# A two-part graph network on one core: the edge pass's step reordered, with most destination terms gathered ahead

**Profiler page.** One profiled execution on the slowest core, in us unless ns is written; L12 is line 12 of the kernel. 1 busy time (PEld: TensorE's weight loads), 2 busy tenths in 40 slices (PEclk: granted clock), 3 DMA queues, 4 the chain that ended last, 5 costly groups with the idle time before them and its releaser, 6 DMA issues. The chain is left out here.

```text
span 2730.6 us, 30357 instructions
## 1 busy us (share of the span) xinstructions
PE 2178.5 (80%) x9258; PEld 1202.9 (44%) x9259; DVE 1403.3 (51%) x3828; ACT 721.6 (26%) x2149; POOL 609.2 (22%) x669
## 2 busy tenths in 40 slices
PE   2358888865766677777777765999989999999999
PEld 1323333333544455554554432444454444644445
DVE  5756666645675665665666654878871010100000
ACT  0223333324444444444444442110000010100000
POOL 4100000036655454645465500000000000000000
PEclk9689999986887877876878787999989999999999
DMA  5043333344444353434344413322222222333332
GB/s 151 8 164 121 119 126 119 127 155 121 115 118 131 88 139 102 136 103 123 104 135 112 117 64 105 97 77 88 86 59 89 85 86 87 87 110 103 116 104 78
DMA packets 249430, 290.33 MB, mean 106 GB/s; under 512 B 53217, under 2 KB 212134, under 8 KB 248998
## 3 DMA queue, kind: packets, MB, share of 16 engines
q1 hardware_dynamic: 195166, 181.12, 21.8%
q0 software_dynamic: 24192, 67.12, 9.6%
q10 hardware_dynamic: 29896, 39.99, 4.1%
HBM read 201.20 MB, written 86.96 MB: 106 GB/s over the span
## 5 line engine op out<-in xcount | busy, mean ns | idle before, releaser
L1902 PE MATMUL PS<-a_sb,y_sb 128*128 128x512 f16 (+2 forms) x4320 | 874.4, 363 | 43.4 <-DVE y_sb L1978 30.8
L1078 POOL DMA_INDIRECT work<-feat_tab,idx_ring x504 | 543.8, 1079 | 434.2 <-ACT idx_ring L1136 292.1
L1902 PEld LDWEIGHTS PS<-a_sb,y_sb 128*128 128x128 bf16 (+1 forms) x4320 | 407.8, 98 | 509.7 <-issue 69.7
L1266 PE MATMUL PS<-work,stg 128*128 128x260 f32 x1008 | 377.0, 540 | 165.4 <-ACT work L1128 115.8
L244 PE MATMUL PS<-side 128*128 128x512 f16 x940 | 259.1, 398 | 148.3 <-ACT side L252 118.1
L1266 PEld LDWEIGHTS PS<-work,stg 128*128 128x128 f32 x1008 | 263.6, 270 | 232.3 <-issue 174.6
L1128 ACT ACTIVATE work<-work 128x64 f32<-128x64 f32 x1344 | 329.4, 334 | 12.3 <-issue 12.3
L234 DVE TENSOR_SCALAR side<-iota_c,col_t 128x512 f16<-128x512 f16 x940 | 330.0, 351 | 0.0
L233 DVE TENSOR_SCALAR side<-iota_c,rel 128x128 f16<-128x128 f16 x940 | 242.5, 258 | 131.1 <-PE PS L244 127.2
L252 ACT ACTIVATE side<-PS 128x512 f16<-128x512 f32 x235 | 136.9, 596 | 456.8 <-PE PS L244 350.3
L1992 DVE TENSOR_TENSOR mean<-PS,rdeg 128x1024 f32<-128x1024 f32 (+1 forms) x24 | 27.2, 1134 | 416.0 <-PE PS L1902 415.7
(11 more groups left out here) (246 smaller groups left out, 1631.9 us busy)
## 6 DMA issues: line engine op xcount, KB each, us to landing
a_sb<-a_tab SPq DMA_DIRECT2D x126, 640.0 KB, 4.4
feat_tab<-stg ACTq DMA_DIRECT2D x120, 260.0 KB, 2.1
a_tab<-side SPq DMA_DIRECT2D x235, 128.0 KB, 1.7
stg<-dst_tab SPq DMA_DIRECT2D x42, 384.0 KB
work<-feat_tab,idx_ring POOLq DMA_INDIRECT x504
h_tab<-outs SPq DMA_DIRECT2D x42, 130.0 KB
h_tab<-outs SPq DMA_DIRECT2D x1, 4160.0 KB, 15.8
stg<-h_tab SPq DMA_DIRECT2D x8, 520.0 KB
```

The source lines that it names most:

```text
L1078: pool.indirect_dma_start(out=ring[:, s, 0:FE], out_offset=None, in_=feat_tab[:, :], in_offset=bass.IndirectOffsetOnAxis(ap=idx_ring[:, s: ...
L1266: mm = pe.matmul(PS[:, OUTS[j], 0:EXT], onehot[:, t, :], ring[:, j * U + t, 0:EXT], start=(t == 0), stop=(t == U - 1), skip_group_check=True)
L1902: mm = pe.matmul(SUMS(ug, n)[:, f, :], y_sb[l % 2][0:rows_of, kb, s, f * P:(f + 1) * P], a_sb[0:rows_of, load % SLOTS, kb % KB, 0:n], star ...
```

**Timings so far.**

| what | us |
|---|---|
| time, median of 3 runs | 2749.13 (2746.25 to 2751.57) |
| the profiled execution, its own time | 2732.65 |
| its span | 2730.6 |
| busy in the span: PE, DVE, ACT, POOL | 2178.5, 1403.3, 721.6, 609.2 |
| 150 to 550 us, feature stage (400 us): PE, DVE, ACT, POOL | 317.7, 265.4, 144.3, 22.2 |
| 650 to 1450 us, edge pass (800 us): PE, DVE, ACT, POOL | 584.5, 509.3, 361.7, 442.8 |
| 2000 to 2730 us, aggregation layers (730 us): PE | 712.4 |

**Computes.**

```python
feat_all = einsum('ni,rhid->rnhd', relu(layernorm(x)), conv_weights)
feat_src = feat_all[edge_type, src]
el = sum(feat_src * attn_l[edge_type], -1)
er = sum(feat_all[edge_type, dst] * attn_r[edge_type], -1)
e  = leaky_relu(el + er, 0.2)
alpha = exp(e - segment_max(e)[dst]);  alpha /= segment_sum(alpha)[dst]
h = segment_sum(alpha[..., None] * feat_src, dst) + h_bias
x = x + h
...                      # second layer: three times
agg = segment_sum(h[src], dst) / deg
h = relu(agg @ W_agg[l] + h @ W_self[l] + b_hid[l])
```

**Patch.**

- For the first 26 of the 42 steps er is no longer made by one-hot products. POOL gathers it in the feature stage from er_tab, tile by tile, into a buffer er_all (312 indirect DMAs of 128 rows of 4 numbers), by indices made with the edge data. The remaining 16 steps make it as before, but the er products stand at the end of PE's step and the selection at the end of DVE's.
- The small el copies of the feature stage go from POOL to ACT.
- DVE scales the first quarter of a step's rows, not the third, at the end of the step before; ACT scales the second quarter at the end of the step before and the third at the start of the step.
- PE's two count-table products are taken apart: the first stands between the first and second quarter sums, the second between the second and third.
- POOL's gathers read the indices from the full table by constant offsets and wait on the quarter sums themselves, without ACT's copies of indices. The orders of SyncE's loads and of the code building on DVE follow.

```diff
@@ -49,6 +49,7 @@
 TURNS = -(-E // (P * TB))
 TURNS_SORTED = -(-(E + ADDED * N) // (P * TB))
 SUBS = TURNS * G
+ER_SUBS = 26
 CT, CR = 7, 4
 T = CT * P
...
         idx_ring = sb("idx_ring", [P, TB], I32)
+        eidx_i, er_all = sb("eidx_i", [P, ER_SUBS * U], I32), sb("er_all", [P, ER_SUBS * U, H])
 
...
                                 continue
+                            if c0 == 0:
+                                n = ER_SUBS * U
+                                e.link(dve.scalar_tensor_tensor(eidx_i[:, :], got[:, 0:n], float(R), typ_t[:, 0:n],
+                                                                ALU.mult, ALU.add))
                             at = c0 * P
                             while at < c1 * P:
                                 sub = at // U
...
-                for q in range(4 * NBLK):
-                    b, r, slot = q // 4, 2 * (q % 4), q % 2
-                    if q >= 2:
-                        pool.wait_ge(s_fs[slot], 16 * (q // 2))
-                    pool.tensor_copy(fout[:, slot, :, F:FE],
-                                     elr[:, b, 0, r * H:(r + 2) * H].rearrange("p (r h) -> p r h", r=2)).then_inc(s_el, 1)
+                with when(pool, 3):
+                    for g in range(ER_SUBS):
+                        if g >= 2:
+                            pool.wait_ge(s_eg[g % 2], 16 * U * (g // 2))
+                        for t in range(g * U, (g + 1) * U):
+                            pool.indirect_dma_start(
+                                out=er_all[:, t, :], out_offset=None, in_=er_tab.rearrange("n (r h) -> (n r) h", h=H),
+                                in_offset=bass.IndirectOffsetOnAxis(ap=eidx_i[:, t:t + 1], axis=0)
+                            ).then_inc(s_eg[g % 2], 16)
                 for slot in range(2):
                     pool.wait_ge(s_fs[slot], 16 * 2 * NBLK)
...
+                def gather(s, sem_, idx):
+                    pool.indirect_dma_start(
+                        out=ring[:, s, 0:FE], out_offset=None, in_=feat_tab[:, :],
+                        in_offset=bass.IndirectOffsetOnAxis(ap=idx, axis=0)).then_inc(sem_, 16)
 
                 with when(pool, 3):
                     for s in range(SUBS):
-                        gather(s // G, s % G)
+                        i, j = at(s)
+                        for q in range(NQT):
+                            if s >= G:
+                                pool.wait_ge(s_gat, num(i, j, NQT, q + 1 - (G - 1) * NQT))
+                            for u in range(q * QT, (q + 1) * QT):
+                                gather(j * U + u, s_ga[j * NQT + q], fidx_i[:, s * U + u:s * U + u + 1])
...
                             act.wait_ge(s_fs[slot], 16 * (q // 2))
                         act.activation(fout[:, slot, :, 0:F], PS[:, cc, :].rearrange("p (r f) -> p r f", r=2), ACT.Copy
                                        ).then_inc(s_fe, 1)
-                        act.wait_ge(s_fe, q + 1)
-                        act.wait_ge(s_el, q + 1)
+                        act.copy(fout[:, slot, :, F:FE],
+                                 elr[:, b, 0, 2 * cc * H:(2 * cc + 2) * H].rearrange("p (r h) -> p r h", r=2)
+                                 ).then_inc(s_fe, 1)
+                        act.wait_ge(s_fe, 2 * q + 2)
                         act.dma_start(feat_tab[0:PADSRC * R, :].rearrange("(n r) f -> n r f", r=R)[
                             b * P:(b + 1) * P, 2 * cc:2 * cc + 2, :], fout[:, slot, :, :]).then_inc(s_fs[slot], 16)
                         for _ in range(BLOCK_W[b] // 4 + (cc < BLOCK_W[b] % 4)):
...
 
-                def scale(i, j, q):
-                    for u in range(QT):
+                def scale(i, j, q, half):
+                    for u in range(half * QT // 2, (half + 1) * QT // 2):
                         s = j * U + q * QT + u
                         for h in range(H):
                             a = ring[:, s, h * D:(h + 1) * D]
                             ins = act.activation(a, a, ACT.Copy, scale=ring[:, s, F + h:F + h + 1])
-                    ins.then_inc(s_sa, 1)
+                    if half:
+                        ins.then_inc(s_sa, 1)
 
                 def index(i, j, q):
 
...
@@ -1141,22 +1173,22 @@
                     act.activation(outs[:, j, 0:EXT], PS[:, OUTS[j], 0:EXT], ACT.Copy).then_inc(s_ev, 1)
 
                 def step(i, j, last=False):
-                    act.wait_ge(s_ex, num(i, j, 1, 2))
-                    scale(i, j, 0)
-                    if j:
-                        keep(i, j - 1)
-                        index(i, j - 1, NQT - 1)
-                    scale(i, j, 1)
-                    index(i, j, 0)
+                    nxt = after(i, j, 1)
+                    for half in range(2):
+                        scale(i, j, 2, half)
                     for k in range(W2):
                         window_act(act, window_no(i, j, k), *window_pair(i, j, k), BBS[0])
-                    index(i, j, 1)
+                    if not isinstance(i, int):
+                        for q in range(NQT):
+                            index(i, j, q)
                     if not last:
                         act.wait_ge(s_rs, num(i, j, 2, 2))
-                        weigh(*after(i, j, 1))
-                    if j == G - 1:
-                        keep(i, j)
-                        index(i, j, NQT - 1)
+                        weigh(*nxt)
+                    keep(i, j)
+                    if not last:
+                        act.wait_ge(s_ex, num(*nxt, 1, 2))
+                        for half in range(2):
+                            scale(*nxt, 1, half)
 
                 def turned(c):
                     act.wait_ge(s_t2, c + 1)
...
@@ -1254,8 +1295,8 @@
 
                 def quarter_sum(i, j, q):
                     pe.wait_ge(s_oh, num(i, j, NQT, q + 1))
-                    if q < NQT - 1:
-                        pe.wait_ge(s_sa, num(i, j, NQT - 1, q + 1))
+                    if q:
+                        pe.wait_ge(s_sa, num(i, j, NQT - 1, q))
                     else:
                         pe.wait_ge(s_sd, num(i, j, 1, 1))
                     if q == 0:
...
+                    w = window_no(i, j, k)
+                    window_pe(pe, w, window_pair(i, j, k)[0], BBS[0], w + 2)
+
                 def step(i, j, last=False):
                     nxt, then = after(i, j, 1), after(i, j, 2)
                     if not last:
...
                     quarter_sum(i, j, 0)
                     if not last:
                         turn_ends(*nxt)
-                        if not (isinstance(i, int) and i * G + j + 2 >= SUBS):
-                            er_of(*then)
+                    add_window(i, j, 0)
                     quarter_sum(i, j, 1)
-                    for k in range(W2):
-                        if k == W2 - 1:
-                            if not last:
-                                turn_carries(*nxt)
-                            old_row(i, j)
-                        w = window_no(i, j, k)
-                        window_pe(pe, w, window_pair(i, j, k)[0], BBS[0], w + 2)
+                    if not last:
+                        turn_carries(*nxt)
+                    old_row(i, j)
+                    add_window(i, j, 1)
                     quarter_sum(i, j, 2)
                     pe.wait_ge(s_rs, num(i, j, 2, 2))
                     settle(pe, i)
@@ -1291,6 +1332,8 @@
                               skip_group_check=True).then_inc(s_grp, 1)
                     if not last:
                         turn_back(*nxt)
+                    if er_turn(*then):
+                        er_of(er_turn(*then))
 
                 def part(c):
...
@@ -1375,14 +1421,17 @@
 
                 CHAIN = 12
 
-                def score(i, j):
+                def score(i, j, o):
                     for q in range(NQT):
                         dve.wait_ge(s_ga[j * NQT + q], i * (16 * QT) + 16 * QT)
-                    dve.wait_ge(s_sel, num(i, j, 1, 2))
+                    if o is None:
+                        er = er_all[:, (i * G + j) * U:(i * G + j + 1) * U, :]
+                    else:
+                        dve.wait_ge(s_sel, num(*o, 1, 2))
+                        er = by_head(er_sel[:, j, :]).rearrange("p h t -> p t h")
                     c = Chain(dve, s_kc, num(i, j, CHAIN, 0))
                     c.link(dve.tensor_tensor(by_head(sc[:, :]).rearrange("p h t -> p t h"),
-                                             ring[:, j * U:(j + 1) * U, F:FE],
-                                             by_head(er_sel[:, j, :]).rearrange("p h t -> p t h"), ALU.add))
+                                             ring[:, j * U:(j + 1) * U, F:FE], er, ALU.add))
                     dve.scalar_tensor_tensor(sc[:, :], sc[:, :], SLOPE, sc[:, :], ALU.mult, ALU.max).then_inc(s_c1, 1)
 
                 def scan(i, j):
...
@@ -1439,40 +1488,40 @@
 
                 def scale(i, j):
                     dve.wait_ge(s_ex, num(i, j, 1, 2))
```

(150 more changed lines are left out.)

19 lines of the change are left out of this document (5 added, 14 removed).

**After the run.** Slower: a run takes 9.3% more time than it did.

The changed kernel takes 3007.9 us (median of 10 runs, 3000.6 to 3012.7) against 2752.4 us before (10 runs): the ratio is 1.093, 95% interval 1.091 to 1.095. The profiled execution took 3005.4 us, its span is 3003.5 us.

The account below looks back on a forecast made before the run. Pool, or DVE's chain, was to bound 26 edge steps at some 16.8 us in place of PE's 20.8 us chain. Savings of 26 x 4.0 + 16 x 2 = 136 us, less 20 us, gave 2635 us, range 2580 to 2700 us.

Parts of the forecast that it names:

- the overlap: Feature stage: 312 er gathers need 432 us, Pool has about 448 us until its first feature gather; they just fit.
- The edge steps without er products: Edge pass, 26 steps: 20.8 us falls to some 16.8 us each, 4.0 us saved, with the 2.87 us of er gone.
- The step that was read for the forecast: Edge pass before the change: a step of about 20.8 us, no engine full, a chain through PE.
- The floor of 16.8 us: The 26 edge steps: Pool's twelve gathers and issue (16.6 us) or DVE's chain (about 16 us) set some 16.8 us.
- Hiding the second count-table product behind a quarter sum: PE's edge step: a quarter sum between the two count-table products hides the second one's 1.27 us wait.
- The 16 steps that keep the er products: Edge pass: er moves behind the last transpose, its selection (about 1.6 us) precedes the scores; about 2 us net saved each.
- The strongest way to the slower side: Feature stage: gathers of 1.7 us beside busy DVE need 624 us, edge pass 176 us late, about 2810 us; slower 0.07.

**Why the prediction was wrong.**

**Main cause.** POOL's 312 er gathers, issued back to back for 412 us in the feature stage, slowed that stage to about a quarter (PE was busy for 19.7 us in 100 in place of 80.7), because ACT and DVE waited for results of PE; in one turn the result came 26.5 us after its modelled end. The first feature gather, with which the edge pass begins, came at 950 us in place of 590. Without the gathers, all else of the change kept, the kernel took 2659.7 us in place of 3007.9, with the first feature gather at 598.6 us.

**The step that failed** was the overlap: the forecast put 432 us of er gathers into 448 us in which POOL was idle, and put their cost for PE, and for ACT and DVE that wait for PE, at nothing. The fit itself was right (412 us), but the feature stage beside them took some 350 us longer. I took work on an engine that is idle as free for the others. I did ask what a busy DVE does to POOL; what POOL's stream does to PE I did not ask. The DMA engines were busy for 0.12 of that stretch, against 0.34 in the kernel before, so the DMA engines' bandwidth is not what ran out.

**What in the stream does it.** The loss falls as the stream gets breaks. With 144 gathers (er for 12 steps), against a first feature gather at 598.6 us without any:

| 144 gathers, POOL issues one every | first feature gather, us | stage lost, us | kernel, us |
|---|---|---|---|
| 1.27 us, unbroken | 745.1 | 146 | 2871.4 |
| 1.50 us, a small memset between | 633.0 | 34 | 2784.4 |
| 1.63 us, at most two not landed | 600.4 | 2 | 2714.9 |
| 3.0 us, each waits for the last to land | 599.1 | 1 | 2718.4 |

It is not the number of gathers nor what they move, which are the same in all four. But the runs differ in what fills the break as well as in the pace, so neither is shown to decide alone; and 312 unbroken gathers at a mean of 1.32 us lost 1.13 us each, more than the 144 at 1.27 us with 1.02 us each, so the mean pace is not the whole measure.

The size of the rows is not it: 312 gathers of 128-byte rows gave 3004.5 us and a first feature gather at 950.5 us. Nor is a busy POOL as such: 312 memsets in their place gave 2725.7 us, by slowing DVE's instructions instead. That PE's updates come late is shown by the records: in one turn of the stage ACT's eviction began 26.5 us after the modelled end of the products that it needed, and 0.03 us after the recorded update for them. The Trainium skill ("Perfetto Trace Analysis", Tensor Engine Instruction) says that the profiler estimates a matmul's end from its size and does not observe it. So whether the matmuls ended late or only their updates came late is not told by these rows, and what inside the chip holds them is not either. One more trait of the records bears on it: from 160 to 555 us, 62 of the 66 recorded updates of PE stand within 0.05 us of a grid of 0.70 us, those of ACT on none, and in the kernel before PE's stand on none. So PE's updates come out in fixed slots there, with 14 gaps of over 10 us between them; what sets the slots stays open.

**The edge steps without er products.** The forecast was 20.8 to 16.8 us a step, 26 x 4.0 = 104 us. Measured from the first to the 26th scaling by DVE: 589.9 us before, 485.9 after, 104.0 us less in 25 steps. The saving was right; its working only in part. The step that was read for the forecast was a short one: these steps took 23.6 us on average before and 19.4 after. The floor of 16.8 us, which POOL's gathers were to set, was not reached: in these 486 us the gathers and their issue took 407 us of POOL. Hiding the second count-table product behind a quarter sum, which was to save 1.27 us, did not work everywhere: in one step it waited 5.03 us, because the first one's eviction began 7.5 us after that product was over, when POOL had just finished a run of gathers. That this is the hold of the feature stage in small, in the stretches between POOL's pauses, fits the rows; no run tests it.

**The 16 steps that keep the er products** were to save 2 us each, 32 us. They cost 37 us: 368.2 us before, 405.3 us after. The change puts the selection, which needs the er products, ahead of the next scores and so ahead of the first quarter sum. In a step shown by the timeline the products were over at 1696.7 us, the selection began at 1704.07 us, 1.5 us after POOL's last gather of a run, and PE idled 9.46 us. From 1450 to 1850 us such waits of the selection add up to 102.8 us in 15 steps. I had priced that path by its instructions' durations alone. How much of it is the new order and how much the late results of PE, no run separates.

**The sum.** By the traces of the two kernels: up to the first scaling 630.3 to 973.1 us, +343; the edge pass 958.1 to 891.1 us, -67 (-104 + 37); the rest 1142.2 to 1139.3 us, -3. That is the +273 us between the spans. The strongest way to the slower side had been named, a start of the edge pass 176 us late, but by another mechanism (slow gathers); the gathers were fast, 1.01 us each, and it was the others that were slow.

**What the trace of before had hinted.** In the edge step that the forecast rests on, POOL's last gather of a run ends at 1011.48 us and the count-table product at 1011.55 us. Its eviction starts only at 1012.83 us:

```profile
1010.07 1.48 PE L244 MATMUL PS<-side 128*128 128x512 f16 x4
...
1010.53 0.95 POOL L1078 DMA_INDIRECT work<-feat_tab,idx_ring  x1 [0.30 <-issue]
...
1012.83 0.60 ACT L252 ACTIVATE side<-PS 128x512 f16<-128x512 f32 x1 [8.11 <-PE PS L244]
```

In the feature stage of that kernel, where POOL does almost nothing, ACT's eviction came 0.24 us after such a product. The waits of the kernel before (650 to 1550 us) also held two rows on results of PE whose end the profile puts down to no instruction:

```profile
DVE tsel L1369 <- remote: 88.2, 19, 6.3
ACT side L252 <- remote: 82.5, 10, 8.5
```

**What to carry to other kernels.**

Before work is moved to an idle POOL, look in the trace at how the engines that will run beside it fare where POOL does that work already: a wait of "remote", or an eviction that starts microseconds after its matmul, beside a run of gathers, can be a price that no busy share shows. A long stream of indirect DMAs beside work that lives on PE's semaphores is worth breaking up; here 144 gathers at one every 1.63 us, with at most two that have not landed, cost the stage 2 us in all, and at one every 1.27 us, unbroken, 1 us each. And before an operation that waits on another engine is put ahead of the chain that sets the step, its wait should be priced, and not its duration alone.

**What the runs showed of the hardware that was not expected.**

- Unbroken gathers of POOL, one every 1.32 us on average, brought PE's busy time from 80.7 to 19.7 us in 100 us with rows of 16 bytes, and to 18.8 us with rows of 128 bytes. For 144 gathers the loss falls steeply with breaks between them, from 146 us at one every 1.27 us to 2 us at one every 1.63 us.
- In such a stretch PE's semaphore updates stood on a grid of 0.70 us (62 of 66 within 0.05 us), which neither ACT's updates nor PE's own in the kernel before show.
- POOL memsets of 128x896 numbers, one behind the other, stretched DVE's code building from 0.25 and 0.35 us to 0.91 and 0.89 us an instruction, about one memset (0.90 us); the gathers did not. The Trainium skill ("GPSIMD Engine Reference", Specifications) says that POOL shares its interfaces to SBUF with VectorE and contends with VectorE's instructions in a 2-port mode or with two SBUF inputs. The memsets' numbers fit that, if the code building runs in such a mode, which no run here shows.
